# Matrix products with an unread result, put in front of six kinds of TensorE steps of the first two tiles

### What is the reference?

```python
# x: 32 x 64 x 256, f32; ctx: 32 x 1601 x 256; itok: 32 x 64, ids below 128
x = x + xattn(layernorm(x), ctx, itok)    # 16 heads; query i sees keys itok[i]-8 .. itok[i]
x = x + ssm(layernorm(x))                 # in-projection, 4-tap convolution, scan over 64 steps, 8 heads, out-projection
x = x + moe(layernorm(x))                 # 32 experts of width 96, the best 8 of a softmax gate
```

### What does the change do?

A helper `stay_busy(n)` issues n matrix products, the identity (128 x 128) by 512 columns of the constants, into the PSUM bank `ps_y`, whose content no step reads. It first waits until the folded value weights of the setup are copied, so that the bank is free. It is called in front of, or among, the waits of these steps: the third and fourth query products of tile 1 (2 products each), the two halves of the first turning of the probabilities of tiles 0 and 1 (3 each, behind the wait for the probabilities), and for tile 0 the gate branch of the scan (`z`), the turning of the scan's input (`xh_`) and of its output (`scanT`) (3 each). That is 25 products in all. Nothing else is changed.

```diff
                     else:
+                        if t == 1:
+                            stay_busy(2)
                         pe.wait_ge(q_parts, t * 12 + 3 * (n - 1))
...
+            def stay_busy(products):
+                pe.wait_ge(s_value_ev, NP_)
+                for _ in range(products):
+                    mm(ps_y[:], ident, c_sb[:, 0:512], start=True, stop=True)
...
                     pe.wait_ge(prob_done, t * NB + b + 1)
                     if b == 0:
+                        if t < 2:
+                            stay_busy(3)
                         pe.wait_ge(masked, t * NB + 2)
...
             def z(t):
+                if t == 0:
+                    stay_busy(3)
                 pe.wait_ge(dt_raw, t + 1)
...
             def xh_(t):
+                if t == 0:
+                    stay_busy(3)
                 pe.wait_ge(zsilu_done, t + 1)
...
             def scanT(t):
+                if t == 0:
+                    stay_busy(3)
                 pe.wait_ge(yg_done, t + 1)
```

### What did one profiled run look like?

One profiled execution on the slowest core, in us unless ns is written; L12 is line 12 of the kernel. 1 busy time (PEld: TensorE's weight loads), 2 busy tenths in 40 slices (PEclk: granted clock), 3 DMA queues, 4 the chain that ended last, 5 costly groups with the idle time before them and its releaser, 6 DMA issues. The chain is left out here.

```text
span 1074.6 us, 16635 instructions
## 1 busy us (share of the span) xinstructions
PE 1012.1 (94%) x5606; PEld 749.3 (70%) x5606; DVE 735.2 (68%) x1703; ACT 435.8 (41%) x1282; POOL 335.7 (31%) x405
## 2 busy tenths in 40 slices
PE   5676899999999999999999999999999999999999
PEld 4454677767677777768777676777767687767666
DVE  3656785858678685868858586775858677683642
ACT  1324352533535253353535335352533535353322
POOL 1203152241515224151513415152241515132231
PEclk9787999999999999999999999999999999999999
DMA  9430000000000000000000000000000000000000
GB/s 346 184 138 1 22 1 6 20 2 25 2 26 1 7 20 2 26 1 26 2 7 20 2 25 1 27 1 7 20 2 26 1 27 1 12 1 2 5 6 5
DMA packets 13335, 28.46 MB, mean 26 GB/s; under 512 B 3424, under 2 KB 9760, under 8 KB 12576
## 3 DMA queue, kind: packets, MB, share of 16 engines
q1 hardware_dynamic: 13216, 26.94, 7.3%
HBM read 24.84 MB, written 2.10 MB: 25 GB/s over the span
## 5 line engine op out<-in xcount | busy, mean ns | idle before, releaser
L1070 POOL TENSOR_TENSOR h<-gu,e_w 128x384 f32<-128x384 f32 x128 | 115.8, 909 | 335.2 <-DVE gu L1387 184.1
L754 PE MATMUL ps_g<-w_sb,xnT 128*128 128x384 f32 x512 | 189.6, 493 | 1.7 <-DVE gu L1379 1.1
L763 PE MATMUL ps_u<-v_sb,xnT 128*128 128x384 f32 x512 | 189.4, 493 | 0.0
L786 PE MATMUL ps_y<-w_sb,hT 128*128 128x256 f32 x768 | 187.9, 381 | 0.0
L786 PEld LDWEIGHTS ps_y<-w_sb,hT 128*128 128x128 f32 x768 | 140.1, 190 | 26.4 <-ACT hT L983 3.1
L1211 DVE TENSOR_TENSOR q_rotary<-ps,c_sb 32x512 f32<-32x512 f32 (+1 forms) x192 | 133.1, 693 | 25.2 <-ACT qT L877 19.6
L754 PEld LDWEIGHTS ps_g<-w_sb,xnT 128*128 128x128 f32 x512 | 88.8, 190 | 53.2 <-issue 11.4
L763 PEld LDWEIGHTS ps_u<-v_sb,xnT 128*128 128x128 f32 x512 | 89.3, 190 | 45.5 <-issue 7.9
L983 ACT ACTIVATE hT<-ps_t 128x384 f32<-128x384 f32 x128 | 62.1, 485 | 134.8 <-PE ps_t L776 134.7
L1387 DVE TENSOR_TENSOR gu<-gu,ps_u 128x384 f32<-128x384 f32 x128 | 70.5, 551 | 64.9 <-PE ps_u L763 61.4
L976 ACT ACTIVATE g_th<-ps_g 128x384 f32<-128x384 f32 x128 | 62.7, 490 | 115.9 <-PE ps_g L754 115.9
(11 more groups left out here) (150 smaller groups left out, 1525.7 us busy)
## 6 DMA issues: line engine op xcount, KB each, us to landing
w_sb<-w SPq DMA_DIRECT2D x2, 3072.0 KB, 18.4
ctx_sb<-ctxT SPq DMA_DIRECT2D x16, 256.0 KB, 2.8
v_sb<-v SPq DMA_DIRECT2D x1, 3072.0 KB, 19.0
x_in<-xt SPq DMA_DIRECT2D x16, 128.0 KB, 2.2
x_res<-xt SPq DMA_DIRECT2D x16, 128.0 KB, 2.0
w_sb<-w_o SPq DMA_DIRECT2D x1, 2048.0 KB, 9.5
out<-x SPq DMA_DIRECT2D x16, 128.0 KB, 1.7
win_sb<-w_in SPq DMA_DIRECT2D x1, 1160.0 KB, 11.8
```

The costliest lines, as they stand in the source:

```text
L754: ins = mm(ps_g[:, 0:GW], xnT[:, 2, c, :], w1_sb[:, c, g * GW:(g + 1) * GW], start=(c == 0), stop=(c == DC - 1))
L763: ins = mm(ps_u[:, 0:GW], xnT[:, 2, c, :], v1_sb[:, c, g * GW:(g + 1) * GW], start=(c == 0), stop=(c == DC - 1))
L786: ins = mm(ps_y[:, 0:D], hT[:, g % 2, c, :], w2_sb[:, g * GC + c, :], start=(g == 0 and c == 0), stop=(g == G - 1 and c == GC - 1))
L1070: gp.tensor_tensor(h[:, g % 2, :].rearrange("p (e f) -> p e f", e=EG), gu[:, g % 2, :].rearrange("p (e f) -> p e f", e=EG), e_w[:, g * EG: ...
```

### How fast was the old version?

| | before |
|---|---|
| median of 3 runs | 1075.04 us (1073.29 to 1075.71) |
| profiled execution: time, span | 1076.9 us, 1074.6 us |
| TensorE matmul busy (PE) | 1012.1 us, 94% |
| VectorE (DVE), ScalarE (ACT), GpSimd (POOL) busy | 735.2, 435.8, 335.7 us |
| mean granted TensorE clock | 0.984 of full speed |

### Faster or slower?

Change in run time: +1.3%.

| | before | after |
|---|---|---|
| median of 5 runs | 1075.04 us (1073.29 to 1075.71) | 1090.32 us (1088.68 to 1090.88) |
| ratio to before, 95% interval | | 1.0132, 1.0117 to 1.0147 |
| profiled execution: time, span | 1076.9, 1074.6 us | 1088.68, 1086.9 us |
| TensorE matmul busy (PE) | 1012.1 us | 1032.3 us |
| mean granted TensorE clock | 0.984 | 0.992 |

A forecast was written before the change was run, and what follows sets the result against it. A chain through all engines sets the first rounds' pace; from about 120 us TensorE is busy nearly throughout. Terms 3.5 + 0.5 + 4 + 2.5 - 4.5 = 6 us later gave 1081 us, range 1074.5 to 1086.

The forecast's parts named there:

- A delay of the first rounds is carried to the end: From about 120 us TensorE is busy nearly throughout at full clock, so early gains or losses last to the end.
- One product was put at about 1.0 us: Price of a 512-column product on TensorE, from the gate branch: three 3.0 us, all 25 about 25 us.
- The six products ahead of tile 0's turnings: Before tile 0's two half turnings: 6.0 us less 0.63 us of waiting and what the clock returns, 3.5 us later.
- the query and gate products: Products of the query steps and gate branch: in waits of about their length, slack behind, 0 to 1 us (0.5 summed).
- tile 1's nine products: Before the scan's input: 9.0 us, less a 2.29 us wait and some 3 us from full clock behind, 4 us later.
- those ahead of the scan's output: Three products in front of the scan's output meet 0.51 us of waiting: 2.5 us later.
- 4.5 us to be given back: First rounds: earlier clock falls that may be avoided, and slack on other engines, may return 4 to 5 us.
- the other way that the prediction named: Full clock throughout 50 to 110 us, products vanish in other engines' waits: near 1071 us; faster had chance 0.2.

### Why was the prediction wrong?

Forecast were 1081 us (1074.5 to 1086); measured were 1090.3, against 1075.0 before.

**The cause of the loss.** The 12 products in front of the turnings of the probabilities start only when the probabilities have come, and by then all but 0.2 us of the turning's wait is over, so they add their own time to a chain that sets the pace of the first rounds. With each product cut from 512 columns to 1, the same 25 products in the same places cost 0.36% instead of 1.32%, 3.9 instead of 14 us. The 12 alone, without the others, cost 0.92% (9.9 us); the 13 others alone cost nothing (ratio 1.0000, 0.9987 to 1.0013). Moved ahead of the wait that they stood behind, the 12 let the whole change cost 0.62%. The costs of the two sets don't simply add up (9.9 and 0 against 14 us). One reason stands in the traces: with the 12 in place the wait of 2.29 us ahead of the scan's input is gone, so the three products there, which filled that wait when the 13 stood alone, add their whole 2.6 us in the changed kernel. The stretches at half clock also move from kernel to kernel; what that adds was not separated.

**A delay of the first rounds is carried to the end: right.** The 10.4 us lost by 119 us were 10.9 us in the last but one tile. In between the lateness swung from 5.4 to 9.9 us, but only in and just ahead of the rounds in which TensorE's one branch took long in one kernel and not in the other; no engine's slack took the loss up.

**One product was put at about 1.0 us: right at full clock, not at half.** Three took 2.74 us where the clock was full and 4.54 us where it was not; the first three of tile 0 met half clock.

**The terms of the first rounds.** The six products ahead of tile 0's turnings were put at 3.5 us and cost 5.0, the query and gate products at 0.5 and cost 0.65, tile 1's nine products at 4 net of the clock and cost 3.0 (5.3 at the scan's input, less 2.3 that the work behind regained by running at full clock), those ahead of the scan's output at 2.5 and cost 2.0. Together 10.5 us were forecast and 10.7 measured, counted from the keys of tile 1, which stand ahead of any product. That the sum fits so well is in part luck: one term was 1.5 us too low and two were 1.0 and 0.5 too high.

**The step that failed is the next one: 4.5 us to be given back** by falls of the clock that would no longer come and by slack on other engines. Nothing came back. Of the four falls that the kernel before had from 50 us on, only the one during the scan (97.6 to 104.4 us) did not come again, and what that gave is the 2.3 us already counted with tile 1. The falls of 53.2 and 60.1 us came again at 51.5 and 65.2 us. The long one ahead of tile 1's turnings, from 87.4 to 94.2 us before, came again from 92.5 to 99.3 us; it goes with a wait of 2.93 us for VectorE, which got no product: in all six traces the clock fell between 0.7 us before the end of this wait and 2.3 us after it. The keys of tile 2 and the sums of the decay, two lines of the kernel before and the same two after:

```profile
87.78 2.07 PE L563 MATMUL ps<-wk_sb,ctx_sb 128*128 128x128 f32 x8 [2.93 <-DVE probs L1232]
91.84 1.92 PE L693 MATMUL ps<-scan_a,c_sb 128*128 128x512 f32 x2
```

```profile
93.18 2.08 PE L563 MATMUL ps<-wk_sb,ctx_sb 128*128 128x128 f32 x8 [2.93 <-DVE probs L1247]
97.24 1.92 PE L704 MATMUL ps<-scan_a,c_sb 128*128 128x512 f32 x2
```

Same durations, same wait, 5.40 us later. The kernel with the 13 harmless products alone shows how little a fuller clock gave: from 40 to 120 us the granted clock was 0.96 against 0.87, and from the first product to the scan 2.3 us were gained, net of the ten products issued by then; the three ahead of the scan's output took 2.0 us of it back. That kernel also came nearest to the other way that the prediction named, a full clock throughout and products that vanish in waits (near 1071 us): it took 1076.25 us against 1076.38.

**What the forecast had no term for** adds 1.9 us in the profiled pair: long branches in other rounds (-1.7 and +2.1 us) and a fall of the clock at 1045 us (+1.5 us) that the kernel before did not have in its profile. With the 4.5 us this makes up the difference between the 6 us forecast and the 12.3 us between the two spans.

**What stays open.** The ratio stands for 12.6 to 15.8 us, the two profiled executions differ by 11.8 us in time. The profiled execution of before was a long one (1076.9 us, the median 1075.04), that of after the shortest of its five (1088.68, the median 1090.32), so 3.5 us closer together than the medians, which differ by 15.3 us. Why executions of one kernel differ by these 2 us is not explained: only one execution of each kernel has a trace, and both the late falls of the clock and the waits at branches may differ in the others. That the late fall of the clock is caused by the change was not shown; it may be a matter of when the wait of 2.5 us happens to come. Of the four other kernels' traces, one has such a fall, at 1043.6 us with the 12 products moved ahead of the wait, and three have none.

### What carries over to other kernels?

Work that is to fill a wait must be issued ahead of the wait that ends last, not behind it: look in the timeline at what released the step, and whether the filler could have started before that. What it lasts beyond that wait still costs: with the 12 products ahead of the wait the change cost 6.7 us. In a chain through several engines a full TensorE clock is worth at most what the matmuls on that chain lose at half clock; sum those from the rows first, and set the filler's whole duration against them. Don't count a fall of the clock as given back when the wait that it goes with gets no filler: the longest fall here came again. And before two mean clocks are compared, see from where on each trace has recorded the clock.

### What did the runs show of the hardware that was not expected?

**Which rounds have a long branch goes with the number of instructions ahead of it.** The branch at the end of each round took 0.3 to 0.4 us (once 0.75) or 3.3 to 3.9 us, and most full rounds that begin or end with a long one lasted 1 to 2 us longer (62.7 to 63.8 us against 61.8). Long ones:

```
before                             rounds 1 2 3 4, 10 11 12
after, 25 products                 rounds 1, 7 8 9, 14 15 16
25 products of one column          rounds 1, 7 8, 14 15 16 (9: 0.75 us)
25 products, 12 ahead of the wait  rounds 1, 7 8 9, 14 15 16
12 products alone                  rounds 1 2 3, 8 9 10, 15 16
13 products alone                  rounds 1 2 3, 8 9 10, 15 16
```

Kernels with the same count agree (but for round 9 of the third), whatever the width or place of the products, and so do 12 and 13 products of quite different steps. The page of the profile shows how instructions come in; its line on the queue (packets, MB, share) of the kernel before:

```profile
q8 instruction: 66, 1.08, 0.4%
```

That is 16.4 KB a packet. In a round with a long branch the first of two such loads starts about 1 us behind the branch's start (before: the branch of 734.6 us, loads at 735.6 and 738.8 us); at a short one the first was there already (the branch of 297.6 us, loads at 294.3 and 298.7 us). The Trainium skill, "Runtime: NRT & Kernel Launch", section "Instruction fetch mechanics", says that instructions are refilled in blocks of 16 KiB and that "a taken branch whose target isn't in the current 2-page window forces a DMA fetch of the target page before execution can continue"; the packets' size and the two lengths of the branch agree with it. The row doesn't tell which engine's instructions were loaded, and that the place in the block decides was not tried by itself.

**Half clock can fall on the filler itself.** The granted clock had two levels, 0.50 and 1.00 (the Trainium skill, "TensorE: Matmul & The Clock Gate", Part 1, names the same two, 1.2 and 2.4 GHz). In the changed kernel it fell at 51.5 us, just after TensorE had waited 1.64 us, and the three products that follow that wait ran mostly at half speed, 4.54 us against 2.74 at full. The like wait of 1.47 us in tile 1, at 101 us, was followed by no fall.
